# Graph layer with residual layernorm on eight cores: one normalization changes its engine, one copy and one sum of squares change their place, waits change their order

**Profiler page.** The page is one execution under the profiler, slowest core; times in us unless marked ns, Lnnn a source line. Parts: engine busy times, 40 slices in busy tenths (PEclk is TensorE's granted clock), DMA queues, the critical chain, the costliest instruction groups (busy, mean ns, idle before and its releaser), DMA issues.

```text
span 108.9 us, 1639 instructions; the slowest of 8 cores (108.0 to 108.9 us)
## 1 busy us (share of the span) xinstructions
PE 101.2 (93%) x556; PEld 87.6 (80%) x556; DVE 77.1 (71%) x104; ACT 55.7 (51%) x74; POOL 5.2 (5%) x8
## 2 busy tenths in 40 slices
PE   5995999999999999999999999999999999999900
PEld 4773888888888889989988998899998888888900
DVE  0325884817999999996799911999963679854570
ACT  5220473377557638704950007999399315436640
POOL 0000000000000000000000000000000790000000
PEclk9999999999999999999999999999999999999998
DMA  2977999999999999999999920000000000000252
GB/s 42 172 249 251 409 345 302 334 349 325 355 355 340 352 328 346 328 304 361 309 328 200 299 94 0 0 0 0 0 6 0 0 0 0 0 0 0 99 192 97
DMA packets 5383, 20.34 MB, mean 187 GB/s; under 512 B 512, under 2 KB 640, under 8 KB 3840
## 3 DMA queue, kind: packets, MB, share of 16 engines
q1 hardware_dynamic: 5376, 20.25, 57.3%
HBM read 19.20 MB, written 1.05 MB: 186 GB/s over the span
## 4 chain that ended last, share of the span: by engine, by line
PE 81%; DMA 6%; DVE 4%; ACT 3%; issue 2%; SPq 1%; DVEq 0%; ACTq 0%
PE agg L574 18%; PE agg L575 18%; PE agg L576 18%; DMA raw<-operands 6%; PE acc L576 4%; PE acc L575 4%; PE acc L574 4%; PE agg L605 3%; PE agg L608 3%; PE agg L611 2%; ACT sums L371 2%; PE acc L651 2%; PE acc L646 2%; PE acc L645 2%; DVE sums L502 1%
## 5 line engine op out<-in xcount | busy, mean ns | idle before, releaser
L410 DVE TENSOR_TENSOR lo<-raw,hi 128x512 fp32r<-128x512 f32 (+3 forms) x24 | 34.8, 1465 | 11.8 <-ACT hi L318 7.1
L574 PE MATMUL agg<-hi 128*128 128x512 f32 (+1 forms) x102 | 36.5, 358 | 0.0
L575 PE MATMUL agg<-lo,hi 128*128 128x512 f32 (+1 forms) x102 | 36.5, 358 | 0.0
L576 PE MATMUL agg<-hi,lo 128*128 128x512 f32 (+1 forms) x102 | 36.5, 358 | 0.0
L318 ACT ACTIVATE hi<-raw 128x2048 fp32r<-128x2048 f32 (+1 forms) x11 | 17.6, 1604 | 14.9 <-DMA raw<-operands 8.0
L576 PEld LDWEIGHTS agg<-hi,lo 128*128 128x128 f32 x102 | 19.3, 189 | 2.9
L574 PEld LDWEIGHTS agg<-hi 128*128 128x128 f32 x102 | 19.3, 189 | 2.7
L575 PEld LDWEIGHTS agg<-lo,hi 128*128 128x128 f32 x102 | 19.3, 189 | 2.6
L316 ACT ACTIVATE hi<-raw 128x1536 fp32r<-128x1536 f32 x5 | 7.4, 1488 | 12.1 <-PE agg L576 11.0
L410 DVE TENSOR_TENSOR lo<-sums,hi 128x2048 fp32r<-128x2048 f32 x5 | 11.4, 2288 | 0.0
L576 PE MATMUL acc<-hi,lo 128*128 128x256 f32 x40 | 11.3, 283 | 0.0
(11 more groups left out here) (76 smaller groups left out, 111.2 us busy)
## 6 DMA issues: line engine op xcount, KB each, us to landing
raw<-operands SPq DMA_DIRECT2D x12, 1024.0 KB, 14.2
raw<-operands SPq DMA_DIRECT2D x8, 256.0 KB, 7.2
raw<-operands SPq DMA_DIRECT2D x4, 512.0 KB, 10.6
w_raw<-weight SPq DMA_DIRECT2D x1, 1024.0 KB, 14.1
residual<-x_rows SPq DMA_DIRECT2D x1, 1024.0 KB, 18.9
out<-sums SPq DMA_DIRECT2D x4, 256.0 KB, 2.1
bias_all<-bias SPq DMA_DIRECT2D x1, 256.0 KB, 16.9
eye_raw<-identity SPq DMA_DIRECT2D x1, 64.0 KB, 17.6
```

The lines of the kernel that those rows point to most:

```text
L410: return nc.vector.tensor_tensor(destination, source, high.bitcast(FP32), ALU.subtract)
L574: nc.tensor.matmul(target, left_hi, right_hi, start=start, stop=False)
L575: nc.tensor.matmul(target, left_hi, right_lo, start=False, stop=False)
L576: return nc.tensor.matmul(target, left_lo, right_hi, start=False, stop=stop)
```

**Starting point.**

| what | value |
|---|---|
| time, median of 3 runs | 110.42 us (110.28 to 111.11) |
| the profiled execution's own time, span of its slowest core | 110.45 us, 108.9 us (core 6) |
| spans of the eight cores | 108.0 to 108.9 us |
| TensorE, VectorE, ScalarE busy | 101.2, 77.1, 55.7 us |
| TensorE in the chain that ended last | 81% of the span |
| chain of waits from 84.90 to 97.83 us | TensorE's matmuls alone, one behind another |
| store of a tile, issue to landing | 2.1 us (median of four) |

**Computes.**

```python
def reference(x, adj, weight, bias):          # x 4096x512, adj 4096x4096, weight 512x512, all float32
    support = jnp.matmul(x, weight)
    output = jnp.matmul(adj, support) + bias
    z = x + output
    m = jnp.mean(z, axis=-1, keepdims=True)
    v = jnp.var(z, axis=-1, keepdims=True)
    return (z - m) / jnp.sqrt(v + 1e-5)
```

**Change tried.** ScalarE normalizes the third tile (`normalize(2)`), behind the copy of the last right half; VectorE did so before, ahead of the last tile's chain. On ScalarE the squares of the last tile's left half stand ahead of `normalize(1)`, and the copy of the first part product stands ahead of the sums over bias and rows. On VectorE `row_shift` is made behind the part products' sums. Two groups of waits of VectorE are put in another order.

```diff
@@ scalar
+            act.wait_ge(w_lo_ready, FBLOCKS)
+            act.wait_ge(part_products_complete, 1)
+            nc.scalar.activation(joined[:, 0:2, 0:HALF], part_products[:, 0], ACT.Copy).then_inc(first_product_copied, 1)
+
             act.wait_ge(bias_landed, DMA)
             nc.scalar.activation(normal[:, 0], bias_all[:], ACT.Copy, accum_out=bias_sum[:]).then_inc(bias_sum_ready, 1)
...
-            act.wait_ge(w_lo_ready, FBLOCKS)
-            act.wait_ge(part_products_complete, 1)
-            nc.scalar.activation(joined[:, 0:2, 0:HALF], part_products[:, 0], ACT.Copy).then_inc(first_product_copied, 1)
...
             add_squares(2)
             make_root(2)
+            add_squares(left)
             normalize(1)
-            add_squares(left)
             add_squares(right)
             make_root(LAST)
             nc.scalar.activation(y[:, LAST, HALF:FEATURES], finish[right][2], ACT.Copy).then_inc(right_copied, 1)
+            normalize(2)
@@ vector: the next lines now stand behind the four part product operations, ahead of the joins
             dve.wait_ge(row_sum_ready, TILES)
             dve.wait_ge(bias_sum_ready, 1)
             nc.vector.tensor_scalar(row_shift[:], row_sum[:], bias_sum[:], -1.0 / FEATURES, ALU.add,
                                     ALU.mult).then_inc(row_shift_ready, 1)
@@ vector, the end
-            dve.wait_ge(rstd_ready, LAST)
-            nc.vector.tensor_scalar(normal[:, 2], y[:, 2], rstd[:, 2], 1.0, ALU.mult, ALU.mult).then_inc(third_normalized, 1)
...
+            dve.wait_ge(root_ready, TILES)
             dve.wait_ge(inverse_ready, TILES)
-            dve.wait_ge(root_ready, TILES)
             nc.vector.tensor_scalar(negative_guess[:], root[:, LAST], inverse[:, LAST], -0.5, ALU.mult,
                                     ALU.mult).then_inc(negative_guess_ready, 1)
...
+            dve.wait_ge(right_copied, 1)
             dve.wait_ge(guess_ready, 1)
             dve.wait_ge(correction_ready, 1)
-            dve.wait_ge(right_copied, 1)
             nc.vector.tensor_scalar(normal[:, LAST], y[:, LAST], guess[:], correction[:], ALU.mult,
                                     ALU.mult).then_inc(last_normalized, 1)
@@ sync
-                if t < 2:
+                if t < LAST:
                     sp.wait_ge(normalized, t + 1)
-                elif t == 2:
-                    sp.wait_ge(third_normalized, 1)
```

More of the change, by code:

```diff
@@ L212, in build_program @@
         normalized = sem("normalized")
-        third_normalized = sem("third_normalized")
         last_normalized = sem("last_normalized")
@@ L458, in _ @@
                 low_of_shifted(w_lo[:, f], w_raw[:, f], w_shift[:, f:f + 1], w_hi[:, f]).then_inc(w_lo_ready, 1)
[L459 to L462, removed]
             upper, lower = joined[:, 0:2], joined[:, 2:4]
@@ L478, in _ @@
                                     ALU.subtract).then_inc(lower_right_ready, 1)
+            dve.wait_ge(row_sum_ready, TILES)
+            dve.wait_ge(bias_sum_ready, 1)
+            nc.vector.tensor_scalar(row_shift[:], row_sum[:], bias_sum[:], -1.0 / FEATURES, ALU.add,
+                                    ALU.mult).then_inc(row_shift_ready, 1)
             dve.wait_ge(lower_right_ready, 1)
```

**Effect.** New time over old: 1.0074, so slower.

The changed kernel took 111.51 us (median of nine runs, 110.82 to 112.06) beside 110.94 us for the kernel before in the same comparison: ratio 1.0074 (1.0047 to 1.0102), slower by 0.7%.

What follows compares the result with a forecast made beforehand. TensorE was taken to bound the kernel up to its last product, leaving only the last tile's finish to change: 0.61 - 0.15 - 0.14 = 0.32 us later, plus 0.1 for the store, some 0.4 together: 110.8 us, range 110.3 to 111.3.

Steps and rivals of the forecast that it cites:

- The direction and the main cause: ScalarE, last tile: second tile's normalization falls between left and right squares, holding ScalarE 0.63 us; kernel slower, 110.8 us.
- The size of that step: ScalarE, last tile: the right squares, which ended at 104.24, end about 0.61 us later, near 104.85.
- The two savings: VectorE, last tile: third tile's normalization no longer holds back the quarter, 0.15 us; two waits reordered, 0.14 us.
- The step that failed: VectorE up to TensorE's last product: moving copy and row shift gives slack there and nothing at the end.
- The store: End of kernel: third store, issued only about 0.6 us ahead of the last, may hold it back by 0.1 us.
- The sum: Last normalization 0.61 - 0.15 - 0.14 = 0.32 us later; with the store together some 0.4 us.
- The way to the other side: ScalarE, last tile: reordered squares cost nothing, y's left half being ready early; only savings of 0.29 us remain: 110.1 us.

Runs made afterwards that it cites:

- the second (1.0056): The unmodified changed kernel measured once more against the kernel before, in a later comparison: 111.04 us, ratio 1.0056 (1.0033 to 1.0079).

**Why the prediction was wrong.**

**The direction and the main cause were right.** It was forecast that the kernel would end later because the second tile's normalization, moved behind the left half's squares, would stand between the left and the right squares on ScalarE. That is the main cause: with that one line put back, the changed kernel took 110.58 us, ratio 0.9987 (0.9942 to 1.0032) to the kernel before instead of 1.0074, and the last tile's normalization started 0.60 us earlier behind the end of TensorE's products (2.12 instead of 2.72). With the line alone moved in the kernel before, it took 110.73 us, ratio 1.0054 (1.0009 to 1.0099), and the mean of the eight cores' spans was 0.47 us longer (0.33 to 0.60). ScalarE idled 0.53 us waiting for the left half of y, then normalized for some 0.6 us while the right half's product lay finished.

**The size of that step was right.** It was put at 0.61 us for the end of the right squares; with the line alone moved it measured 0.62 (1.21 instead of 0.59 us behind the last product).

**The two savings were right.** VectorE freed of the third tile's normalization was put at 0.15 us and the order of the waits at 0.14; with these parts alone in the kernel before, they measured 0.15 and 0.13, and the span ended 0.29 us earlier behind the last product (4.97 instead of 5.26). The times, ratio 0.9986 (0.9947 to 1.0024), do not resolve so small a gain; the mean of the eight cores' spans was 0.16 us shorter (0.06 to 0.26). The first saving needs no change of engine once the left squares stand first: with these alone moved, VectorE's normalization of the third tile had ended 0.37 us before VectorE's next input came, and of the 0.62 us only 0.46 came through.

**The step that failed: that moving the first copy and the row shift "gives VectorE slack there and the end nothing".** Its premise was that TensorE bounds the kernel up to its last product. The chain of waits of the kernel before (core 6) shows that only up to 97.83 us:

```profile
97.59 0.24 PE acc L651
...
97.93 0.76 DVE sums L502
...
98.77 0.73 ACT sums L371 x2
```

From there, 5.8 us ahead of the end of the last product (103.64), it goes by way of VectorE's y of the second tile (L502) and ScalarE's squares of it (L371) and no more through TensorE, so a VectorE that comes late to these tiles delays the end. TensorE did run on without a gap, and VectorE did wait longer ahead of the first sum of the joined blocks (1.45 us for TensorE, where it was 0.17 for its own work). But the copy pushed ScalarE's row sums back, GpSimd's additions wait for these, and they now ran beside VectorE's low parts of the joined blocks, which took 0.80 and 1.14 us instead of 0.68. Against the end of TensorE's last product y of the first tile began 0.23 us later, and the left half of the last tile's y was ready 0.18 us later (0.19 us ahead of that end instead of 0.37). With the copy and the row shift alone moved in the kernel before, the last normalization started 0.17 us later (2.39 instead of 2.22) and the mean span was 0.26 us longer (0.12 to 0.41); with GpSimd's additions done ahead of the joins in the changed kernel, 0.17 us came back (2.55 instead of 2.72). The prediction looked at what the moved work does to its own engines and not at whom it releases.

**The store was put too dear.** The third store shortly ahead of the last was given an estimated 0.1 us, for which no row was shown; from the end of the last normalization to the end of the span the traces show 2.54 us instead of 2.50, that is 0.04 more.

**The sum.** For the start of the last normalization 0.61 - 0.15 - 0.14 = 0.32 us was forecast and 0.50 measured: the missed 0.18 is all of the difference. With the store it was about 0.4 against 0.55 at the end of the span. In the times, 111.51 us lies 0.71 above the forecast of 110.8. Of this, 0.52 is the level: the forecast stood on the 110.42 us of the first three runs, while the kernel before took 110.94 in the comparison (and 110.34 and 110.6 in the later ones), so the level moves by as much as the effect. On the level of 110.42 the measured ratio gives 110.42 x 1.0074 = 111.2 us, within the range of 110.3 to 111.3; that the time fell outside is as much bad luck with the level as the missed step. The first ratio (0.82 us, interval 0.52 to 1.13) is above what the traces explain, though its interval takes that in; the second (1.0056) fits them. What made the difference between the two was not found.

**The way to the other side** (y ready before the normalization could begin, so that the order of the squares costs nothing) did not come about: ScalarE waited 0.53 to 0.54 us for y on every core of the changed kernel.

**What to carry to other kernels.**

On an engine that works in program order, fill the gap ahead of a late input with work that is ready, and don't put the work that waits first: here the place of one line, the squares of the last tile's left half ahead of the second tile's normalization, was worth 0.60 us at the start of the last normalization, more than all the small savings around it (0.29). When work on one engine is moved, follow also the engines that wait for what now comes later, and look at which instructions they then run beside. Read also where the chain of waits leaves the busiest engine: work behind that point is no slack. A change behind the last product is best read from the end of that product on each core: the steps up to the last normalization agreed to about 0.05 us between the cores of the changed kernel, while times moved by several tenths. The mean of all cores' spans over all runs told effects of 0.16 and 0.26 us from nothing where the time of the slowest core did not.

**What the runs showed of the hardware.**

VectorE and GpSimd held each other up, instruction by instruction. GpSimd's addition of two 128x512 float32 tiles took 1.76 us instead of 1.30, and VectorE's subtraction of two such tiles in SBUF 1.14 instead of 0.68: 0.46 us on either side. (The subtraction ahead of it, beside the end of one GpSimd addition and the start of the next, took 0.80.) Between them, beside the same GpSimd addition, VectorE's addition with one operand in PSUM took 0.69 us, as it did without. The profile shows the blocked time as a longer instruction and not as idle time before it, so a table of waits doesn't show it.

The Trainium skill states this in "SBUF — State Buffer", section "SBUF: two separate sides": a VectorE instruction with two SBUF inputs and a GpSimd instruction that reads SBUF contend for a shared pair of ports, which is an exclusive lock; whichever starts first gets it for the whole instruction, and "the other fully blocks". The traces here agree in the main: 0.46 us lost on either side with two SBUF operands, none with one in PSUM. The two stood side by side for 0.60 us each time (89.88 to 90.48 and 91.04 to 91.64 us), so a little less was lost than the whole overlap.
